# A pipelined state-space block with MLP: own orders for the first and last turn, LoRA in two tiles, three x buffers, squares added on GpSimd

**Profile.** The page is one execution under the profiler, slowest core; times in us unless marked ns, Lnnn a source line. Parts: engine busy times, 40 slices in busy tenths (PEclk is TensorE's granted clock), DMA queues, the critical chain, the costliest instruction groups (busy, mean ns, idle before and its releaser), DMA issues.

```text
span 361.6 us, 9844 instructions
## 1 busy us (share of the span) xinstructions
PE 301.3 (83%) x3887; PEld 211.1 (58%) x3887; DVE 270.0 (75%) x661; ACT 173.9 (48%) x305; POOL 199.6 (55%) x172
## 2 busy tenths in 40 slices
PE   0477079998999898999999997989998999884780
PEld 0353035776577655675667665766676667643670
DVE  2698767698869896798789885789698968973321
ACT  0306752477446834486438732683467446651010
POOL 0000399318881789138952896078926891499201
PEclk9999759999999999999999998999999999998996
DMA  6200400131113110320113011311032101300001
GB/s 179 53 1 4 106 9 0 34 83 38 29 32 77 44 32 8 77 67 2 29 54 96 2 29 33 92 29 29 3 82 66 31 2 46 75 8 24 2 2 34
DMA packets 19095, 14.81 MB, mean 41 GB/s; under 512 B 5045, under 2 KB 14826, under 8 KB 19050
## 3 DMA queue, kind: packets, MB, share of 16 engines
q1 hardware_dynamic: 16090, 13.67, 14.6%
q10 hardware_dynamic: 2960, 0.49, 0.8%
HBM read 3.67 MB, written 2.10 MB: 16 GB/s over the span
## 4 chain that ended last, share of the span: by engine, by line
PE 50%; DVE 34%; issue 6%; ACT 3%; POOL 3%; DMA 2%; SPq 1%; DVEq 0%; POOLq 0%
PE bank L1295 11%; PE bank L1341 7%; PE bank L1342 7%; PE bank L1350 4%; PE bank L1428 3%; PE bank L1443 3%; DVE GT L677 3%; DVE bcsum L558 3%; DVE phl L572 3%; DVE cum L604 3%; PE bank L1360 2%; DVE gT L734 2%; DVE h0l L742 2%; DVE cum L605 2%; PE bank L1293 2%
## 5 line engine op out<-in xcount | busy, mean ns | idle before, releaser
L1341 PE MATMUL bank<-h0h,W 128*128 128x512 f16 x128 | 50.0, 390 | 2.2 <-DVE h0l L742 1.4
L1342 PE MATMUL bank<-h0l,W 128*128 128x512 f16 x128 | 49.8, 389 | 0.0
L1162 POOL TENSOR_TENSOR btmp<-cres,Xre 128x512 f32<-128x512 f32 x8 | 10.2, 1272 | 71.0 <-ACT Xre L1010 71.0
L1295 PE MATMUL bank<-XW,xh 128*128 128x256 f16 x256 | 48.7, 278 | 0.0
L1137 POOL TENSOR_TENSOR rstd<-vare,minus_half 128x4 f32<-128x4 f32 x8 | 8.4, 1049 | 53.2 <-DVE negmean L507 53.2
L1295 PE MATMUL bank<-XW,xl 128*128 128x256 f16 x128 | 35.5, 277 | 0.0
L1042 ACT ACTIVATE h1h<-bank 128x512 f16<-128x512 f32 x32 | 19.0, 593 | 32.2 <-PE bank L1342 31.3
L1295 PEld LDWEIGHTS bank<-XW,xh 128*128 128x128 f16 x256 | 25.4, 99 | 6.8 <-issue 0.2
L742 DVE SCALAR_TENSOR_TENSOR h0l<-bank,h0h 128x512 f16<-128x512 f32 x32 | 22.1, 689 | 8.1 <-ACT h0h L1042 7.8
L742 DVE SCALAR_TENSOR_TENSOR h1l<-bank,h1h 128x512 f16<-128x512 f32 x32 | 22.0, 686 | 7.2 <-ACT h1h L1042 7.0
L677 DVE TENSOR_TENSOR GT<-bank,const 128x512 f32<-128x512 f32 x32 | 19.8, 681 | 8.9 <-PE bank L1370 8.9
(11 more groups left out here) (201 smaller groups left out, 916.7 us busy)
## 6 DMA issues: line engine op xcount, KB each, us to landing
xtok<-in_x SPq DMA_DIRECT2D x8, 256.0 KB, 2.7
cres<-bc SPq DMA_DIRECT2D x32, 64.0 KB, 2.1
cims<-bc SPq DMA_DIRECT2D x32, 64.0 KB, 2.1
bres<-bc SPq DMA_DIRECT2D x32, 64.0 KB, 2.4
bims<-bc SPq DMA_DIRECT2D x32, 64.0 KB, 2.1
out<-osb SPq DMA_DIRECT2D x8, 256.0 KB, 2.3
const<-constants SPq DMA_DIRECT2D x1, 576.0 KB, 5.6
KT<-in_in_proj_w SPq DMA_DIRECT2D x1, 320.0 KB
```

What stands on the lines that cost most here:

```text
L1295: last = M.matmul(dst, tok(x, c, k), w[:, k, :], start=False, stop=(k == TAPS - 1 and q == 2))
L1341: M.matmul(bank[4 + f % 2][:], w, h0h[:, k, :], start=(k == 0), stop=False)
L1342: last = M.matmul(bank[4 + f % 2][:], w, h0l[:, k, :], start=False, stop=(k == MT - 1))
```

**Old kernel.**

| | before |
|---|---|
| device time, median of three | 372.28 us |
| profiled execution: time / span | 364.21 / 361.6 us |
| mean granted TensorE clock | 0.962 |
| TensorE busy | 301.3 us (83%) |
| VectorE busy | 270.0 us (75%) |
| ScalarE busy | 173.9 us (48%) |
| GpSimd busy | 199.6 us (55%) |
| chain that ended last, by engine | TensorE 50%, VectorE 34%, issue 6%, ScalarE 3%, GpSimd 3% |

**Task.**

```python
xn = layernorm(x)
z, xBC, dt = split(xn @ in_proj_w.T)           # 256, 256 + 64 + 64, 4 heads
dt = softplus(dt + dt_bias)
x_ssm, B, C = silu(causal_conv4(xBC) + conv_b) # B, C: 32 complex pairs
theta = clip(theta_base + tanh(xn @ theta_w1) @ theta_w2)   # LoRA of width 48
lam = lambda_base + viscosity_eta * theta**2
log_z = complex(-lam * dt, theta * dt)
S_t = exp(log_z_t) * S_(t-1) + B_t * (x_ssm_t * dt_t)       # complex states
y = real(C_t . S_t) + D * x_ssm
g = y * silu(z);  g = g * rsqrt(mean(g * g) + eps) * norm_w
mlp = s2 * (relu(relu(xn' k0) k1) k2)          # weights of +1 and -1, scaled
out = x + g @ out_proj_w.T + mlp
```

**Modification.**

- The hardware loop over three pairs of turns becomes straight code on every engine.
- The squares of both channel halves are added on GpSimd, in the middle of the turning of C; TensorE then sums one tile per chunk of 128 tokens, where it summed two.
- x has three buffers; the layernorm statistics of sequence n + 2 are taken at the end of turn n, and no longer behind the taps of turn n + 1.
- LoRA: the two halves of the tokens stand side by side in partitions 0 and 64, both products are split in two tiles, and the second product goes to two banks, behind the dt transposes and behind the eviction of the first two G banks.
- The gate works on halves of the tokens with both channel halves each, and the output projection starts on the first half.
- The second low half of h0 moves ahead of the cumulative sum, the first MLP product waits for each tile by itself, and the third K transposes go to bank 5.
- First turn: own orders on TensorE, VectorE and ScalarE; MLP tiles come before the next sequence's transpose. In the first turn and in that of the last sequence VectorE makes the imaginary parts that GpSimd made (of B turned and of B times K in both, of C turned in the first).

```diff
 # VectorE
+            def other_half(step, dst, first, second, op, shape):
+                step(V.tensor_tensor(shape(tmpa), *first, ALU.mult), linked=False)
+                step(V.tensor_tensor(shape(tmpb), *second, ALU.mult))
+                step(V.tensor_tensor(dst[:], tmpa[:], tmpb[:], op))
...
+            def b_times_rotated_im(n):
+                v.wait_ge(b_in.sem, b_in.done(n))
+                v.wait_ge(s_rot.sem, s_rot.done(n))
+                other_half(chain(s_im, EDGES.index(n)), Uim, (bres[:], Rim[:]), (bims[:], Rre[:]), ALU.add, whole)
...
-            def gated(n, p, half):
+            def gated(n, p):
                 step = chain(s_gate, n)
...
+                v.wait_ge(t_y.sem, t_y.done(n))
+                for lo in (0, T // 2):
+                    cols = slice(lo, lo + T // 2)
+                    for half in range(2):
+                        step(V.tensor_tensor(gT[:, half, cols], bank[6 + half][:, cols], z2s[p][:, half, cols], ALU.mult),
+                             linked=False)
...
                 if has_front:
                     bc_taps(n)
-                if next_loaded is not None:
-                    layernorm(n + 1, 1 - p, next_loaded)
...
+                if has_front and not has_next:
+                    b_times_rotated_im(n)
+                    h1_low(n, 1)
+                    final(n - 1, pq, stored)
+                    h1_low(n, 2)
+                    decayed(n, 2)
+                    h1_low(n, 3)
+                    b_and_k_im(n)
+                    largest(n)
+                    add_mlp(n, n % XBUFS)
+                    x_times_dt(n, p)
+                    return
...
                     largest(n)
-                    add_mlp(n, p)
+                    early_layernorm(n + 2)
+                    add_mlp(n, n % XBUFS)
...
+            def first_turn(n, p):
+                bc_taps(n)
+                early_layernorm(n + 1)
+                thetas(n)
...
+                phases(n, lows)
+                exponents(n, True)
+                rotated_im(n)
+                decayed(n, 0)
+                xn_low(n + 1)
+                decayed(n, 1)
+                h1_low(n, 0)
+                b_times_rotated_im(n)
+                h1_low(n, 1)
...
-            with v.Fori(0, SEQS // 2 - 1) as i:
-                pipelined(2 * i + 1, 1, 0, 16 * i + 1, True, True, 16 * i + 32)
-                pipelined(2 * i + 2, 0, 1, 16 * i + 1, True, True, 16 * i + 32)
+            for i in range(SEQS // 2 - 1):
+                pipelined(2 * i + 1, 1, 0, 16 * i + 1, True, True, True)
+                pipelined(2 * i + 2, 0, 1, 16 * i + 1, True, True, True)
...
 # ScalarE
             def theta_input(n):
                 act.wait_ge(t_l2.sem, t_l2.done(n))
-                step(a_th, A.activation(tin[:], bank[3][:], ACT.Identity, bias=base[:, 0:1]))
+                for lo, of in ((0, bank[3]), (T // 2, bank[1])):
+                    cols = slice(lo, lo + T // 2)
+                    step(a_th, A.activation(tin[:, cols], of[:, cols], ACT.Identity, bias=base[:, 0:1]))
...
 # GpSimd
+            def both_squares(n):
+                g.wait_ge(a_gsq.sem, a_gsq.done(n))
+                P.tensor_tensor(gsum[:], gsq[:, 0, :], gsq[:, 1, :], ALU.add).then_inc(s_gsum.sem, 1)
...
                     P.tensor_tensor(btmp[0][:], a[:], f1, ALU.mult).then_inc(sig.sem, 1)
                     P.tensor_tensor(btmp[1][:], b[:], f2, ALU.mult).then_inc(sig.sem, 1)
+                    if between is not None and k == 0:
+                        both_squares(between)
...
+                shared = has_front and not (has_back and has_next)
...
 # TensorE
             def lora2(n):
                 pe.wait_ge(a_tanh.sem, a_tanh.done(n))
-                M.matmul(bank[3][:], tw2[:], th1[:], start=True, stop=True).then_inc(t_l2.sem, 1)
+                for part, into in enumerate((bank[3][:, 0:T // 2], bank[1][:, T // 2:])):
+                    rows = slice(HALF * part, HALF * part + LORA)
+                    last = M.matmul(into, tw2[rows, :], th1[rows, :], start=True, stop=True)
+                last.then_inc(t_l2.sem, 1)
...
             def sums_of_squares(n):
-                pe.wait_ge(a_gsq.sem, a_gsq.done(n))
+                pe.wait_ge(s_gsum.sem, s_gsum.done(n))
                 for c in range(NCH):
-                    for half in range(2):
-                        last = M.matmul(sums_in[:, c:c + 1], gsq[:, half, CH * c:CH * c + CH], all_ones(1),
-                                        start=(half == 0), stop=(half == 1))
+                    last = M.matmul(sums_in[:, c:c + 1], gsum[:, CH * c:CH * c + CH], all_ones(1), start=True, stop=True)
...
                 if has_front:
                     z_products(n)
-                    lora2(n)
                     dt_spread(n)
                 if has_back:
                     pe.wait_ge(s_g[True].sem, s_g[True].at(b, 2))
-                    k_transposes(b, NST[True])
+                if has_front:
+                    lora2(n)
+                if has_back:
+                    k_transposes((0, 1), bank[0])
                     y_wait(b, True, n if has_front else b)
+                    k_transposes((2,), bank[5])
...
+                if has_front and not has_back:
+                    mlp0(n, range(MT))
+                    mlp1(n, (0, 1))
+                    xn_transposed(n + 1)
+                    dt_products(n + 1)
+                    x_products(n + 1, 1)
+                    mlp1(n, (2, 3))
+                    x_products(n + 1, 0)
+                    mlp_out(n)
+                    bc_products(n + 1)
+                    return
```

More of the change, by code:

```diff
@@ L161, in build @@
         ZW = [sb(f"ZW{k}", [128, INNER], F16) for k in range(2)]
-        TW1 = [sb(f"TW1{k}", [128, LORA], F16) for k in range(2)]
+        TW1 = [sb(f"TW1{k}", [128, HALF], F16) for k in range(2)]
         DTW = [sb(f"DTW{k}", [128, HEADS], F16) for k in range(2)]
@@ L181, in build @@
         biasrow = sb("biasrow", [BLK + 1, 128], F16)
-        xtok = [sb(f"xtok{p}", [128, NCH, D]) for p in range(2)]
+        xtok = [sb(f"xtok{p}", [128, NCH, D]) for p in range(XBUFS)]
         osb = [sb(f"osb{p}", [128, NCH, D]) for p in range(2)]
@@ L274, in build @@
         weights = sem("other_weights_loaded")
-        x_in = [sem(f"x_loaded{p}") for p in range(2)]
+        x_in = [sem(f"x_loaded{p}") for p in range(XBUFS)]
         o_out = [sem(f"out_stored{p}") for p in range(2)]
@@ L406, in _, with load @@
         def _(sp):
[L407 to L410, removed]
+            def load(n, b, buf, last_user):
+                if not (isinstance(n, int) and n < XBUFS):
+                    sp.wait_ge(s_mo.sem, s_mo.done(last_user))
+                sp.dma_start(xtok[buf][:], x_dram[b]).then_inc(x_in[buf], 16)
             def store(n, b, p):
@@ L839, in _ @@
             pair(CB[0:1, :], CB[BLK:BLK + 1, :], cb_row[:], BIAS_SCALE)
-            pair(TW1[0][:], TW1[1][:], tw1[:])
+            for k in range(2):
+                setup(V.memset(TW1[k][:, LORA:], 0.0), False)
+            pair(TW1[0][:, 0:LORA], TW1[1][:, 0:LORA], tw1[:])
             v.wait_ge(set_pe, 1)
@@ L877, in _ @@
             dt_steps(0)
-            pipelined(0, 0, 1, None, False, True, 16)
-            with v.Fori(0, SEQS // 2 - 1) as i:
-                pipelined(2 * i + 1, 1, 0, 16 * i + 1, True, True, 16 * i + 32)
-                pipelined(2 * i + 2, 0, 1, 16 * i + 1, True, True, 16 * i + 32)
+            first_turn(0, 0)
+            for i in range(SEQS // 2 - 1):
+                pipelined(2 * i + 1, 1, 0, 16 * i + 1, True, True, True)
+                pipelined(2 * i + 2, 0, 1, 16 * i + 1, True, True, True)
             last = SEQS // 2 - 1
-            pipelined(SEQS - 1, 1, 0, 16 * last + 1, True, True, None)
-            pipelined(SEQS, 0, 1, 16 * last + 1, True, False, None)
+            pipelined(SEQS - 1, 1, 0, 16 * last + 1, True, True, False)
+            pipelined(SEQS, 0, 1, 16 * last + 1, True, False, False)
             v.wait_ge(set_pe, 2)
@@ L897, in _ @@
                         n = SEQS + 2 * i + p
[L898 removed]
+                        layernorm(n, p, 16 * i + 16 * (SEQS // XBUFS + 1) + 16)
                         xn_low(n)
@@ L925, in _ @@
                             state_general(n, c)
-                        for half in range(2):
-                            gated(n, p, half)
+                        gated(n, p)
                         mean_squares(n)
@@ L1054, in squares, with first_turn @@
                 for half in range(2):
-                    act.wait_ge(s_gate.sem, s_gate.at(n, half + 1))
+                    act.wait_ge(s_gate.sem, s_gate.at(n, half + 3))
                     step(a_gsq, A.activation(gsq[:, half, :], gT[:, half, :], ACT.Square, scale=MEAN))
+            def first_turn(n, p):
+                silu_x(n, p, 0)
+                silu_x(n, p, 1)
+                tanh_lora(n)
+                dt_repeated(n)
+                silu_bc(n, True)
+                theta_input(n)
```

(36 more changed lines are left out.)

147 lines of the change are left out of this document (97 added, 50 removed).

**Effect.** New time over old: 0.9894, so faster.

The changed kernel takes 363.55 us (median of 20 runs, 360.69 to 365.84), the kernel before 367.62 us (20 runs, 365.68 to 373.07). The ratio is 0.9894, 95% interval 0.9867 to 0.9922: about 1.1% faster, a quarter of the gain that was forecast. Ratios leave out executions more than 1.5% above the fastest of their kernel, so they can differ from the ratio of two medians, and the traces of the kernel before with straight code alone and with the added sum alone are of executions left out in this way. The profiled execution of the kernel before (364.21 us) was quicker than all its 20 runs, that of the changed kernel (363.69 us) lies at its median; so the two traces (361.6 and 361.9 us) show where time went turn by turn, but hide some 3.5 us of the gain.

A forecast was written before the change was run, and what follows sets the result against it. The prediction took nearly saturated TensorE as the steady turns' limit, with GpSimd's circle of about 37 us just below. It summed 0.5 + 6 + 4.5 + 4.5 = 15.5 us, from 372.28 to about 356.5 us; predicted 356, range 349 to 365.

The forecast's parts named there:

- The straight code, 6 us: Turns at both loop returns last 39.70 and 41.00 us against 37.00; straight code should give back about 6 us.
- The steady turn, 0 to 0.1 us gained: In steady turns TensorE loses work but GpSimd's circle gains little: 0 to 0.1 us a turn, 0.5 in all.
- GpSimd's circle of waits: Steady turn: Bim, G products, G eviction, theta, phases, sines, back to GpSimd; about 37 us, just below TensorE's limit.
- GpSimd's wait of 1.05 us before the rms: Steady turn: GpSimd's idle time before the rms should shrink as the added sum costs about 1.27 us.
- The first turn, 4.5 us: First turn: new order removes most of TensorE's wait, VectorE with over half the complex products becomes the limit; 4.5 us gained.
- TensorE's wait of 10.0 us: First turn: TensorE waits for the cumulative sum, two MLP tiles queued behind the transpose; the new order removes most of it.
- The last turn, 4.5 us: Last turn: sharing GpSimd's work with VectorE returns 4.5 us of the output layer's wait.
- The output layer's wait of 4.8 us for h1's low half: Last turn: h1's low half is held up by GpSimd's Uim; sharing this work returns 4.5 us.

**Why the prediction was wrong in its size.**

The forecast was 356 us, from a sum of 15.5 us saved (372.28 less 15.5 is 356.8). The direction held, but a quarter of the gain came: 4.1 us, an outcome within 2% to which the forecast gave a chance of 0.12. That 363.55 us lies inside the stated range of 349 to 365 us is luck: the range was set out from 372.28 us, and the kernel before has a median of 367.62 us in 20 runs. The main cause: a reordering on ScalarE makes the mean squares late, GpSimd waits for them, and each of six turns lasts 38.2 us instead of 37.25, which takes back the 6 us that the loop gave. Term by term:

**The straight code, 6 us: right.** The two turns at the loop returns fell from 39.6 and 40.9 us to 38.2 like all others, where an ordinary turn before took 37.25: 6.0 us of stalls are gone. Alone in the kernel before, straight code gave a ratio of 0.986 (0.977 to 0.995). The trace before has 2.04 and 2.05 us of "issue" on TensorE's chain at the two returns, and the trace after none there. The Trainium skill's page "Runtime: NRT & Kernel Launch" (Instruction fetch mechanics) says that a taken branch breaks sequential prefetch, and that execution stalls when the target has not been fetched; these times fit it, though no trace shows a fetch.

**The steady turn, 0 to 0.1 us gained: wrong, and the main cause.** Each of six turns lasts 38.2 instead of 37.25 us, 5.8 us in all, which pays back the loop. The step that failed is the count for GpSimd's circle of waits: the forecast let GpSimd's wait of 1.05 us before the rms take the added sum, and put everything else on the way to the rms at nothing. For the added sum alone this was nearly right: made alone in the kernel before, the wait vanished and an undisturbed turn took 37.5 us; in the changed kernel with ScalarE's order put back it costs 0.43 us a turn (37.44 against 37.01). But the change also has one edit that the forecast did not weigh: on ScalarE the last two high halves of h0 moved ahead of the first exponential,

```diff
                 if has_front:
+                    mlp_high(a_h0, t_h0, h0h, n, (2, 3))
                     decays(n, True, 0)
-                    mlp_high(a_h0, t_h0, h0h, n, (2, 3))
```

and these wait for TensorE. The exponential, K on VectorE, and the mean squares behind K in VectorE's queue come late, and GpSimd waits for the mean squares before it may multiply B. Put back alone, this order brings the turn from 38.2 to 37.44 us and the kernel from 363.6 to 357.5 us; made alone in the kernel before, it lengthens the turn from 37.25 to 38.4 us and the time by 1.9%. Taking the added sum off GpSimd alone leaves the turn at 38.20 us: GpSimd only waits longer (2.21 for 0.86 us). Both undone give 37.01 us. With the late exponential and the added sum both kept, and only the rms and the final sum behind it moved to where nothing waits for the mean squares, the turn took 37.23 us: the wait is the cause. It was the end of a second branch, and that branch grew by more than GpSimd's own work.

**The first turn, 4.5 us: wrong in sign.** The forecast let TensorE's wait of 10.0 us mostly go and made VectorE the new limit, at a price it did not work out. The first residual sum starts at 67.87 us in both kernels. With the added sum off GpSimd and ScalarE's order put back, the steady order in the first turn starts it 2.0 us earlier than the own order (66.21 for 68.18 us). The wait of 10.0 us that was to go became 3.0, 1.1 and 3.5 us, and TensorE ran at half clock behind them, as it did behind the one wait before. VectorE did become the limit, and its price ate the gain: from 31 to 66 us it is busy 32.14 us instead of 24.79, and the residual sum follows its queue without a wait. The forecast did not see that its products take up to 1.75 us beside GpSimd's instead of 0.69; how much of the loss this makes, no run isolates.

**The last turn, 4.5 us: mis-sized.** It measured 0.86 us (37.68 to 36.82). The output layer's wait of 4.8 us for h1's low half, which sharing GpSimd's work was to remove, fell to 1.4 us, but TensorE waits 4.1 us in that turn for low halves of h1 before that, in the second MLP layer. With the added sum taken off GpSimd that turn takes 34.05 us, 3.6 less than before, and with ScalarE's order put back alone 35.26. The added sum stands in the way there, as VectorE's share of B, and the low halves of h1 behind it, wait for GpSimd's C; part of the difference may be TensorE's clock, 0.91 on average with the sum and 1.00 without. No run takes the sharing out by itself, so what it is worth alone is not shown. The tail after that turn grew by 1.4 us, with TensorE at half clock in part of it (0.81 on average, 0.87 before). This may be chance between executions: two kernels of this study with the same code from there on took 26.36 us at a clock of 0.86 and 27.87 us at 0.81.

So of 15.5 us the loop gave its 6.0, the six turns took 5.8, the first turn gave nothing and the last one and the tail together took 0.5. In the two traces this comes to nothing; the medians lie 4.1 us apart, as the trace before shows a quick execution. What the typical execution before loses beyond its trace is not shown. Late loads of x are a candidate: two kernels with the old two buffers had the layernorm wait over a microsecond for x in a turn, and no trace with three buffers has such a wait; but neither has the trace before.

**What to carry to other kernels.**

An idle time before an operation with two inputs is not room for more work on one of them: it tells that the other input is later, so find what sets that one before counting on the gap, and go through every reordered line on its path. When an edit alone changes nothing, make it together with its rival: two branches that join hide each other. Before products are shared between VectorE and GpSimd, price them as they run side by side: where both read SBUF at the same time, here 0.69 us became up to 1.75 on VectorE and 1.27 up to 1.80 on GpSimd.

**What the runs showed of the hardware.**

The hindrance between VectorE and GpSimd also seems to reach tiny VectorE operations on SBUF: the 128x4 epsilon sum took 0.93 us in a turn of the kernel that moved the added sum to VectorE and the rms between GpSimd's products, where it ended together with a GpSimd product, and 0.17 us in the changed kernel. A load of x landed 3.89 to 4.74 us after its issue in four turns of two kernels with two buffers for x, at a median of 2.7 us in the kernel before.
